# Fourth stage of a two-layer kernel: the next batch's statistics, root, norm, transposes and bias sum at later places in the batch

## The chip, the cores and the metric

One Trainium2 chip, and one of its cores. The metric is the device time of one execution in microseconds (us). "Before" is given as the median of three runs.

## The reference, cut to what matters

The reference runs four sublayers on x of 8 batches x 512 rows x 256 columns, each with a layer norm ahead of it and a residual around it. The last one is what the change touches:

```
x = x + _L0_xattn_ref(_layernorm(x), ctx, ...)      # stage a: 16-head cross attention
x = x + _L0_ffn_ref(_layernorm(x), ...)             # stage b: gated feed-forward with ternary weights
x = x + _L1_xattn_ref(ctx, _layernorm(x), mask, b)  # stage c: 8-head cross attention
x = x + _L1_ffn_ref(_layernorm(x), w1, b1, w2, b2)  # stage d: the stage of this change

def _L1_ffn_ref(x, w1, b1, w2, b2):                 # w1 256 x 1024, w2 1024 x 256
    h = gelu(x @ w1 + b1)                           # exact gelu
    return h @ w2 + b2
```

## The kernel before, in words

The four stages run one after the other, each over the 8 batches; a stage leaves its result in DRAM. The fourth stage is the function `gelu_ffn`, and nothing outside it is changed. Every large product is made in float32r with both operands split into a high and a low part, and three matmuls stand for one product (`product`, lines 2109 to 2113). The order on each engine is written out by hand, with one semaphore per kind of event; there is no planner.

One batch b of the fourth stage ("a body" below, lines 2050, 2084, 2136, 2157, 2202) goes as follows. Two buffers, picked by the batch's parity, hold the input rows x_in and the output rows xo; there is one xn (normed rows), one x_psum, one pair xT (the transposed normed rows, high and low), one pair hs (all 8 inner tiles, high and low), two h, two h_psum and two y_psum.

- **TensorE** computes 8 inner tiles m = 0 to 7 (`hidden`, 6 matmuls of 512 columns each, into h_psum[m % 2]); tile m waits until the gelu of tile m - 2 has emptied its bank. Then come the 8 transposes of the next batch (`turn_x(b + 1)`, line 2142), which wait for xn_done, and then 4 output tiles t = 0 to 3 (`output`, 24 matmuls of 256 columns each, into y_psum[t % 2]). Within output tile 0 the matmuls on part c of hs wait for the low half of inner tile c. Output tile t waits until xo of tile t - 1 has emptied its bank (`max(t - 1, 0)` tiles done).
- **ScalarE** makes each gelu from h_psum into h[m % 2]. Before gelu m it waits for h_lo, that is, until VectorE has taken the low part of inner tile m - 2 out of h[m % 2]. After the 8 gelus it copies the transposed rows of the next batch out of x_psum as the high part (`x_high`).
- **GpSimd** rounds each h to its high part hs[0] (line 2089). Behind inner tile 3 it raises the next batch's variance to the power -0.5 (`root`, line 2069), and behind all 8 it adds b2 to the next batch's input rows in place (`add_b2`, line 2073), once these have been normed.
- **VectorE** takes h minus the high part as the low part hs[1] (line 2206, "the subtraction" below). Behind inner tile 0 it stands in `statistics` for the next batch: wait for that batch's input rows, four bn_stats, four bn_aggr, add epsilon. Behind inner tile 5 it norms the next batch's rows (`normalise`, 4 instructions). Behind the 8 subtractions it makes the low part of the transposed rows (`x_low`), and then the four xo (line 2220), output tile plus input rows.
- **SyncE** waits for the four xo of batch b, stores them, and then loads the input rows of batch b + 2 into the x_in that batch b has used (lines 2052 to 2055). So the rows of batch b + 1 are asked for when batch b - 1 ends.

The last batch has no next one: its body holds the inner tiles and output tiles alone.

Of the kernel before, what the change touches and what calls it, by code (L numbers as in the profile page):

```python
# [35 lines left out]
def identity(nc, pool, ident, sem):  # L36

    nc.gpsimd.memset(ident[:, :], 0.0).then_inc(sem, 1)
    pool.wait_ge(sem, 1)
    nc.gpsimd.affine_select(out=ident[:, :], in_=ident[:, :], compare_op=ALU.not_equal, fill=1.0,  # L40
                            base=0, pattern=[[-1, P]], channel_multiplier=1).then_inc(sem, 1)


def alone(eng):

    eng.nop(nofuse=True)
# [1939 lines left out]
def gelu_ffn(nc, batches, x3, w1, b1, w2, b2, out):  # L1986
# [3 lines left out]
    def all_batches(eng, body):  # L1990

        body(0, 0, False, False)
        body(0, 1, False, False)
        with eng.Fori(1, batches // 2 - 1) as k:
            body(k, 0, False, False)
            body(k, 1, False, False)
        body(batches // 2 - 1, 0, False, True)
        body(batches // 2 - 1, 1, True, True)

    with ExitStack() as es:  # L2000
# [60 lines left out]
        @block.gpsimd  # L2061
        def _(pool):
            identity(nc, pool, ident, const_done)
            nc.gpsimd.memset(half[:, :, :], -0.5).then_inc(const_done, 1)
            pool.wait_ge(const_done, 3)

            def root(b):
                pool.wait_ge(stats_done, b + 1)
                nc.gpsimd.tensor_tensor(rstd[:, :, 0:1], mv[:, :, 1:2], half[:, :, :], ALU.pow).then_inc(rstd_done, 1)

            def add_b2(b, i):
                pool.wait_ge(xn_done, b + 1)
                nc.gpsimd.tensor_tensor(x_in[i][:, :, :], x_in[i][:, :, :], b2_all[:, :].unsqueeze(1).to_broadcast(
                    [P, QT, D]), ALU.add).then_inc(b2_added, 1)

            root(0)
            pool.wait_ge(w_loaded[0], 16)
            nc.gpsimd.tensor_scalar(w1s[0][:, :, :], w1_raw[:, :, :], 1.0, 0.0, ALU.mult, ALU.add).then_inc(w1_split, 1)
            pool.wait_ge(w_loaded[1], 16)
            nc.gpsimd.tensor_scalar(w2s[0][:, :, :], w2_raw[:, :, :], 1.0, 0.0, ALU.mult, ALU.add).then_inc(w2_split, 1)  # L2080
            pool.wait_ge(b_loaded, 16 * (FC + 1))
            add_b2(0, 0)

            def body(k, i, last, final):
                b = k * 2 + i
                for m in range(FC):
                    pool.wait_ge(gelu_done, b * FC + (m + 1))
                    alone(pool)
                    nc.gpsimd.tensor_scalar(hs[0][:, m, :], h[m % 2][:, :], 1.0, 0.0, ALU.mult, ALU.add  # L2089
                                            ).then_inc(h_hi, 1)  # L2090
                    if m == 3 and not last:
                        root(b + 1)
                if not last:
                    add_b2(b + 1, 1 - i)
            all_batches(pool, body)


        @block.tensor
        def _(pe):
            def turn_x(b):  # L2100
                pe.wait_ge(xn_done, b + 1)
                pe.wait_ge(x_lo, b)
                out_ = x_psum[:, :].rearrange("p (c t m) -> p c t m", c=DC, t=QT)
                for c in range(DC):
                    for t in range(QT):
                        mm = nc.tensor.transpose(out_[:, c, t, :], xn[:, t, c * P:(c + 1) * P], ident[:, :])  # L2106
                mm.then_inc(x_turned, 1)

            def product(out_, a, b, start, stop):

                for n, (u, w) in enumerate(((0, 0), (0, 1), (1, 0))):
                    mm = nc.tensor.matmul(out_, a[u], b[w], start=(start and n == 0), stop=(stop and n == 2))  # L2112
                return mm

            def hidden(b, m):
                pe.wait_ge(gelu_done, b * FC + max(m - 1, 0))
                for c in range(DC):
                    mm = product(h_psum[m % 2][:, :], [w[:, c, m * P:(m + 1) * P] for w in w1s],
                                 [t[:, c, :] for t in xT], c == 0, c == DC - 1)
                mm.then_inc(h_full, 1)  # L2120

            def output(b, t):
                pe.wait_ge(y_done, b * QT + max(t - 1, 0))
                for c in range(FC):
                    if t == 0:
                        pe.wait_ge(h_lo, b * FC + (c + 1))
                    mm = product(y_psum[t % 2][:, 0:D], [a[:, c, t * P:(t + 1) * P] for a in hs],
                                 [w[:, c, :] for w in w2s], c == 0, c == FC - 1)
                mm.then_inc(y_full, 1)

            pe.wait_ge(const_done, 2)
            turn_x(0)
            pe.wait_ge(w1_split, 2)
            pe.wait_ge(w2_split, 2)

            def body(k, i, last, final):
                b = k * 2 + i
                pe.wait_ge(x_lo, b + 1)
                for m in range(FC):
                    hidden(b, m)  # L2140
                if not last:
                    turn_x(b + 1)
                for t in range(QT):
                    output(b, t)
            all_batches(pe, body)


# [21 lines left out]
        @block.vector  # L2169
        def _(dve):  # L2170
            def statistics(b, i, loads):
                dve.wait_ge(x_loaded[i], loads * 16)
                for t in range(QT):
                    nc.vector.bn_stats(stats[:, t, :], x_in[i][:, t, :]).then_inc(chain, 1)  # L2174
                dve.wait_ge(chain, b * (2 * QT) + QT)
                alone(dve)
                for t in range(QT):
                    nc.vector.bn_aggr(mv[:, t, :], stats[:, t, :]).then_inc(chain, 1)  # L2178
                dve.wait_ge(chain, b * (2 * QT) + 2 * QT)
                nc.vector.tensor_scalar(mv[:, :, 1:2], mv[:, :, 1:2], 1e-5, None, ALU.add).then_inc(stats_done, 1)  # L2180

            def normalise(b, i):
                dve.wait_ge(rstd_done, b + 1)
                for t in range(QT):
                    ins = nc.vector.tensor_scalar(xn[:, t, :], x_in[i][:, t, :], mv[:, t, 0:1], rstd[:, t, :],  # L2185
                                                  ALU.subtract, ALU.mult)
                ins.then_inc(xn_done, 1)

            def x_low(b):
                dve.wait_ge(x_hi, b + 1)  # L2190
                nc.vector.tensor_tensor(xT[1][:, :, :], x_psum[:, :].rearrange("p (c m) -> p c m", c=DC),  # L2191
                                        xT[0][:, :, :].bitcast(F32), ALU.subtract).then_inc(x_lo, 1)

            statistics(0, 0, 1)
            normalise(0, 0)
            for raw, parts, done in ((w1_raw, w1s, w1_split), (w2_raw, w2s, w2_split)):
                dve.wait_ge(done, 1)
                nc.vector.tensor_tensor(parts[1][:, :, :], raw[:, :, :], parts[0][:, :, :].bitcast(F32), ALU.subtract  # L2198
                                        ).then_inc(done, 1)
            x_low(0)  # L2200

            def body(k, i, last, final):
                b = k * 2 + i
                for m in range(FC):
                    dve.wait_ge(h_hi, b * FC + (m + 1))
                    nc.vector.tensor_tensor(hs[1][:, m, :], h[m % 2][:, :], hs[0][:, m, :].bitcast(F32), ALU.subtract  # L2206
                                            ).then_inc(h_lo, 1)
                    if not last:
                        if m == 0:
                            statistics(b + 1, 1 - i, k + (i + 1))  # L2210
                        if m == 5:
                            normalise(b + 1, 1 - i)
                if not last:
                    x_low(b + 1)
                dve.wait_ge(b2_added, b + 1)
                for t in range(QT):
                    dve.wait_ge(y_full, b * QT + (t + 1))
                    if t == 0:
                        dve.wait_ge(stored[i], k * 16)
                    nc.vector.tensor_tensor(xo[i][:, t, :], y_psum[t % 2][:, 0:D], x_in[i][:, t, :], ALU.add  # L2220
                                            ).then_inc(y_done, 1)
            all_batches(dve, body)


# [30 lines left out]
```

## Time and profile before

| | |
|---|---|
| median of 3 runs | 3764.7 us (3764.45 to 3771.76) |
| the profiled execution's own time | 3765.37 us |
| its span, first to last instruction | 3763.3 us |
| TensorE's share of the span that is busy | 91% |
| fourth stage: first inner matmul to last xo | 3536.3 to 3759.9 us |
| granted TensorE clock over the span, mean share of full speed | 0.964 |

The profile is one execution. Times in it count from the first instruction. A row of the timeline gives start, duration, engine, line and what is written from what; in square brackets stands how long the engine was idle before the instruction and what released it. Instructions of one kind that follow each other may be merged into one row (x4). Matmuls are pipelined: the distance between starts is what one costs. The mean clock of a stretch is given as a share of full speed, so 0.50 throughout is the lower level, 1.2 GHz, and 1.00 the upper, 2.4 GHz.

### The profile page before, as it was taken

To read this page: it belongs to the slowest core of one execution; us is meant where nothing else is said; L and a number is where in the kernel's file an instruction comes from. 1 tells how busy PE (TensorE), PEld (TensorE's weight loads), DVE (VectorE), ACT (ScalarE), POOL (GpSimd) and SP (SyncE) were. 2 spreads that over 40 slices of the span, in tenths; PEclk is the share of its full clock that TensorE was granted. 3 is DMA by queue.
4 is the path that set the end of the run, shared out by engine and by line. 5 is a ranking of instruction groups with operands and counts; after the bars stand their busy time and mean duration, and the time that the engine had idled before them with its cause. 6 is when DMAs were issued, how large, how long until landed. Compare 5 with 4: busy or idle time off the path is not lost. (4 is left out here: it accounts for less than half of the span.)

```text
span 3763.3 us, 62205 instructions
## 1 busy us (share of the span) xinstructions
PE 3442.5 (91%) x21714; PEld 2535.1 (67%) x21730; DVE 2231.4 (59%) x4481; ACT 1772.9 (47%) x2718; POOL 855.0 (23%) x1016
## 2 busy tenths in 40 slices
PE   7999999999999999999999999995554899999688
PEld 6887887778788778778878877784232444444477
DVE  4554656455456555546546564553796777876354
ACT  3554545455445445445545453552443566666221
POOL 2111211211121121112112112111011355555432
PEclk8999999999999999999999999998787899999899
DMA  4232213223222312222322132221013444542111
GB/s 115 64 83 57 70 48 93 55 66 89 62 52 69 93 49 69 81 55 64 83 64 70 48 93 52 66 66 67 23 56 103 122 124 127 131 112 68 52 34 34
DMA packets 261604, 275.52 MB, mean 73 GB/s; under 512 B 33888, under 2 KB 189920, under 8 KB 261344
## 3 DMA queue, kind: packets, MB, share of 16 engines
q1 hardware_dynamic: 260768, 271.36, 27.4%
q8 instruction: 152, 2.49, 0.3%
q10 hardware_dynamic: 576, 0.79, 0.1%
q14 instruction: 108, 0.88, 0.1%
HBM read 116.86 MB, written 16.78 MB: 36 GB/s over the span
## 5 line engine op out<-in xcount | busy, mean ns | idle before, releaser
L820 DVE CUSTOM_DVE_ANT_0 a_scored<-a_slot,a_zero 128x1024 f32<-128x1024 f32 x512 | 624.6, 1220 | 445.6 <-PE a_slot L555 411.5
L745 ACT ACTIVATE a_probs<-a_scored,a_bias 128x1024 f32<-128x1024 f32 x512 | 591.4, 1155 | 472.1 <-DVE a_bias L824 464.2
L566 PE MATMUL a_tb<-a_ident,a_probs 128*128 128x128 f32 x4096 | 532.6, 273 | 4.5 <-DVE a_pt L830 4.2
L566 PEld LDWEIGHTS a_tb<-a_ident,a_probs 128*128 128x128 f32 x4096 | 476.6, 141 | 73.9 <-DVE a_pt L830 6.7
L584 PE MATMUL a_pv<-a_pt,a_v 128*64 128x256 f32 x4096 | 515.9, 391 | 0.0
L830 DVE COPY a_pt<-a_tb 128x512 f32<-128x512 f32 x512 | 350.0, 684 | 182.3 <-PE a_tb L566 180.3
L751 ACT COPY a_pt<-a_tb 128x512 f32<-128x512 f32 x512 | 299.6, 585 | 232.0 <-PE a_tb L566 219.7
L584 PEld LDWEIGHTS a_pv<-a_pt,a_v 128*64 128x64 f32 x4096 | 288.6, 137 | 143.6 <-issue 65.8
L1820 ACT ACTIVATE c_pT<-c_slot,c_pen_key 128x1024 f32<-128x1024 f32 x256 | 284.9, 1114 | 206.2 <-PE c_slot L1731 202.9
L1634 POOL TENSOR_TENSOR c_ps<-c_pT 128x512 f32<-128x512 f32 x256 | 322.0, 1288 | 259.8 <-ACT c_pT L1820 259.8
L1924 DVE CUSTOM_DVE_ANT_0 c_plain<-c_slot,c_penalty 128x1024 f32<-128x1024 f32 x256 | 306.7, 1221 | 111.1 <-PE c_slot L1686 109.9
L365 POOL TENSOR_SCALAR a_wkh<-a_wk_raw 128x512 fp32r<-128x512 f32 x64 | 39.7, 620 | 1371.6 <-PE a_bank L458 1365.0
L456 PE MATMUL a_bank<-a_wvh,a_cTh 128*128 128x256 f32 x1024 | 301.2, 294 | 0.0
L457 PE MATMUL a_bank<-a_wvl,a_cTh 128*128 128x256 f32 x1024 | 289.5, 283 | 0.0
L458 PE MATMUL a_bank<-a_wvh,a_cTl 128*128 128x256 f32 x1024 | 289.3, 283 | 0.0
L456 PE MATMUL a_bank<-a_cTh,a_wkh 128*128 128x512 f32 x512 | 218.8, 427 | 12.5 <-DVE a_kl L851 12.0
L555 PE MATMUL a_slot<-a_kst,a_qs0h 128*128 128x512 f32 x512 | 214.4, 419 | 0.5 <-DVE a_rowmax L820 0.5
L456 PEld LDWEIGHTS a_bank<-a_wvh,a_cTh 128*128 128x128 f32 x1024 | 195.4, 191 | 24.6 <-issue 24.6
L851 DVE TENSOR_TENSOR a_kl<-a_bank,a_kh 128x512 fp32r<-128x512 f32 x128 | 88.5, 692 | 206.8 <-ACT a_kh L712 206.8
L555 PE MATMUL a_slot<-a_kst,a_qs1h 128*128 128x512 f32 x512 | 209.6, 409 | 0.0
L458 PE MATMUL a_bank<-a_cTh,a_wkl 128*128 128x512 f32 x512 | 202.2, 395 | 0.0
L555 PE MATMUL a_slot<-a_kst,a_qs1l 128*128 128x512 f32 x512 | 201.5, 393 | 0.0
(253 smaller groups left out, 6144.7 us busy)
## 6 DMA issues: line engine op xcount, KB each, us to landing
a_kst<-a_kh SPq DMA_DIRECT2D x256, 128.0 KB, 2.3
a_kst<-a_kl SPq DMA_DIRECT2D x256, 128.0 KB, 2.3
a_ctx_in<-in_ctx SPq DMA_DIRECT2D x32, 512.0 KB, 4.6
a_wk_raw<-in_L_xattn_Wkv SPq DMA_DIRECT2D x64, 256.0 KB, 2.9
a_wv_raw<-in_L_xattn_Wkv SPq DMA_DIRECT2D x32, 512.0 KB, 4.8
c_kT<-c_kh SPq DMA_DIRECT2D x128, 128.0 KB, 2.4
a_wq_raw<-in_L_xattn_Wq SPq DMA_DIRECT2D x64, 128.0 KB, 2.9
a_qs0h<-a_qs0h SPq DMA_DIRECT2D x64, 128.0 KB, 2.3
```

The lines of the kernel that those rows point to most:

```text
L456: nc.tensor.matmul(out, a[0], b[0], start=start, stop=False)
L457: nc.tensor.matmul(out, a[0], b[1], start=False, stop=False)
L458: return nc.tensor.matmul(out, a[1], b[0], start=False, stop=stop)
L555: mm = nc.tensor.matmul(slot[i][:, cols], qs[par][w][:, e, t * P:(t + 1) * P], kst[par][e][:, cols], start=(w == 0), stop=(w == 1))
L566: mm = nc.tensor.transpose(tb[k][:, j * P:(j + 1) * P], p[s % 2][:, m:m + P], ident[:, :])
L584: mm = nc.tensor.matmul(pv[e * DH:(e + 1) * DH, h, :], v[:, k, col:col + DH], pt[h][:, e, k, :], start=(k == 0), stop=(k == MT - 1))
L745: nc.scalar.activation(p[s % 2][:, :], scored[s % 2][:, :], ACT.Exp, bias=bias[par][:, s:s + 1], scale=SCALE, accum_out=dsum[par][:, s:s + ...
L751: nc.scalar.copy(pt[h][:, e, 0:4, t * P:(t + 1) * P], tb[0][:, :].rearrange("p (k q) -> p k q", k=4)).then_inc(tb_free[0], 1)
L820: nc.vector.tensor_tensor_reduce(scored[s % 2][:, :], src[:, :], zero[:, 0:1].to_broadcast([P, M]), 1.0, LEAST, ALU.add, ALU.max, rowmax[: ...
L830: nc.vector.tensor_copy(pt[h][:, e, 4:8, t * P:(t + 1) * P], tb[1][:, :].rearrange("p (k q) -> p k q", k=4)).then_inc(tb_free[1], 1)
L1634: ins = nc.gpsimd.tensor_tensor(ps[j % 2][:, e, :], pT[(c - 1) % RING][:, e, :], pT[c % RING][:, e, :], ALU.add)
L1924: nc.vector.tensor_tensor_reduce(plain[s % 2][:, :], src[:, :], penalty[:, :], 1.0, -BIG, ALU.add, ALU.max, top[X % 2][:, e, t:t + 1]).the ...
```

## The change

On GpSimd the next batch's root moves from behind inner tile 3 to behind inner tile 7. On TensorE the next batch's 8 transposes move from ahead of output tile 0 to behind it. On VectorE the next batch's statistics move from behind inner tile 0 to behind inner tile 3, its norm from behind inner tile 5 to behind inner tile 7, and its x_low from ahead of the xo of output tile 0 to behind it. The bias sum add_b2 keeps its place in GpSimd's program; it waits for the norm, and so comes after it. The numbers of instructions and of DMAs stay as they are.

```diff
@@ gpsimd
                     nc.gpsimd.tensor_scalar(hs[0][:, m, :], h[m % 2][:, :], 1.0, 0.0, ALU.mult, ALU.add
                                             ).then_inc(h_hi, 1)
-                    if m == 3 and not last:
-                        root(b + 1)
                 if not last:
+                    root(b + 1)
                     add_b2(b + 1, 1 - i)
@@ tensor
                 for m in range(FC):
                     hidden(b, m)
-                if not last:
-                    turn_x(b + 1)
                 for t in range(QT):
                     output(b, t)
+                    if t == 0 and not last:
+                        turn_x(b + 1)
@@ vector
-                    if not last:
-                        if m == 0:
-                            statistics(b + 1, 1 - i, k + (i + 1))
-                        if m == 5:
-                            normalise(b + 1, 1 - i)
+                    if m == 3 and not last:
+                        statistics(b + 1, 1 - i, k + (i + 1))
                 if not last:
-                    x_low(b + 1)
+                    normalise(b + 1, 1 - i)
                 dve.wait_ge(b2_added, b + 1)
                 for t in range(QT):
...
                     nc.vector.tensor_tensor(xo[i][:, t, :], y_psum[t % 2][:, 0:D], x_in[i][:, t, :], ALU.add
                                             ).then_inc(y_done, 1)
+                    if t == 0 and not last:
+                        x_low(b + 1)
```

## Rows read from the trace of the kernel before

**Rows 1.** Waits, from 3530 us on: waiting line, releaser, us in total, times, longest.
```profile
ACT d_h L2162 <- DVE d_hsl L2206: 24.6, 8, 3.8
DVE d_stats L2174 <- DMA d_x_in<-x: 12.0, 6, 2.2
```

**Rows 2.** Chain that ended last, part in batch 4: start, us, engine, tile, line.
```profile
3651.53 0.44 DVE d_xo L2220
...
3652.72 4.38 DMA d_x_in<-x
...
3659.93 0.70 ACT d_h L2162
```

**Rows 3.** Timeline of TensorE, batch 1's first matmul, then batch 4.
```profile
3564.71 0.39 PE L2112 MATMUL d_ph<-d_xTh,d_w1h 128*128 128x512 f32 x1
...
3651.33 0.39 PE L2112 MATMUL d_ph<-d_xTh,d_w1h 128*128 128x512 f32 x1
...
3660.68 0.50 PE L2112 MATMUL d_ph<-d_xTh,d_w1h 128*128 128x512 f32 x1 [2.18 <-ACT d_h L2162]
...
3666.85 1.09 PE L2106 MATMUL d_px<-d_ident,d_xn 128*128 128x128 f32 x8 [1.71 <-DVE d_xn L2185]
3667.70 0.36 PE L2112 MATMUL d_py<-d_w2h,d_hsh 128*128 128x256 f32 x1
...
3679.19 0.39 PE L2112 MATMUL d_ph<-d_xTh,d_w1h 128*128 128x512 f32 x1
```

**Rows 4.** Timeline of TensorE, POOL and DVE, the last batch.
```profile
3736.65 0.40 PE L2112 MATMUL d_ph<-d_xTh,d_w1h 128*128 128x512 f32 x1
...
3748.89 0.62 POOL L2089 TENSOR_SCALAR d_hsh<-d_h 128x512 fp32r<-128x512 f32 x1 [0.78 <-ACT d_h L2162]
...
3739.75 0.69 DVE L2206 TENSOR_TENSOR d_hsl<-d_h,d_hsh 128x512 fp32r<-128x512 f32 x1 [2.48 <-POOL d_hsh L2089]
...
3749.55 0.69 DVE L2206 TENSOR_TENSOR d_hsl<-d_h,d_hsh 128x512 fp32r<-128x512 f32 x1 [0.71 <-POOL d_hsh L2089]
...
3759.44 0.42 DVE L2220 TENSOR_TENSOR d_xo<-d_py,d_x_in 128x256 f32<-128x256 f32 x1 [2.40 <-PE d_py L2112]
```

**Rows 5.** Timeline of DVE and TensorE, batch 0 (its next rows had landed).
```profile
3541.33 0.50 PE L2112 MATMUL d_ph<-d_xTh,d_w1h 128*128 128x512 f32 x1 [0.40 <-ACT d_h L2162]
...
3542.09 0.69 DVE L2206 TENSOR_TENSOR d_hsl<-d_h,d_hsh 128x512 fp32r<-128x512 f32 x1 [6.02 <-POOL d_hsh L2089]
...
3544.69 1.28 DVE L2206 TENSOR_TENSOR d_hsl<-d_h,d_hsh 128x512 fp32r<-128x512 f32 x2
```

**Rows 6.** Timeline of POOL and DVE, batch 4; the norm of batch 3; one bias sum.
```profile
3661.36 1.02 POOL L2069 TENSOR_TENSOR d_rstd<-d_mv,d_half 128x4 f32<-128x4 f32 x1
...
3663.22 0.96 POOL L2089 TENSOR_SCALAR d_hsh<-d_h 128x512 fp32r<-128x512 f32 x1 [0.24 <-ACT d_h L2162]
...
3663.01 0.69 DVE L2206 TENSOR_TENSOR d_hsl<-d_h,d_hsh 128x512 fp32r<-128x512 f32 x1 [0.89 <-POOL d_hsh L2089]
...
3636.65 1.68 DVE L2185 TENSOR_SCALAR d_xn<-d_x_in,d_mv,d_rstd 128x256 f32<-128x256 f32 x4
...
3666.88 2.76 POOL L2073 TENSOR_TENSOR d_x_in<-d_x_in,d_b_all 128x1024 f32<-128x1024 f32 x1 [0.23 <-DVE d_xn L2185]
...
3666.72 3.48 DVE L2206 TENSOR_TENSOR d_hsl<-d_h,d_hsh 128x512 fp32r<-128x512 f32 x2
3670.12 1.21 DVE L2191 TENSOR_TENSOR d_xTl<-d_px,d_xTh 128x1024 fp32r<-128x1024 f32 x1
...
3528.55 4.24 POOL L2073 TENSOR_TENSOR d_x_in<-d_x_in,d_b_all 128x1024 f32<-128x1024 f32 x1 [0.30 <-DVE d_xn L2185]
```

**Rows 7.** Windows: stretch, its us, busy by engine, then clock, DMA share, GB/s.
```profile
3574.00:3575.00 1.00, 1.00 (x2) 0.82 (x3) 0.25 (x1) 0.55 (x1) 0.90 (x2) 0.50 0.00 0
3577.00:3578.00 1.00, 1.00 (x5) 0.79 (x5) 0.02 (x1) 0.65 (x1) 0.20 (x1) 0.84 0.00 0
...
3651.70:3679.60 27.90, 24.01 (x154) 20.98 (x153) 14.02 (x27) 6.43 (x9) 9.16 (x10) 1.00 0.12 38
```

## The prediction

> **What bounds the kernel now.** I read the waits of the fourth stage first, then the chain, then each engine's timeline for one middle batch and for the last one, and the clock last. The waits name two that lead to TensorE [rows 1]: VectorE waits for the next batch's rows in 6 batches (12.0 us), and ScalarE's gelu waits for the subtraction in 8 places (24.6 us). The chain joins them [rows 2]: the last xo of batch 3 starts at 3651.53, the load is under way at 3652.72 and lands 4.38 us later, at 3657.10; only then do the statistics run, then the subtraction behind them, and the gelu that needs it starts at 3659.93. The reader is to see that VectorE stands in a wait for a DMA with the subtraction of inner tile 1 queued behind it.
>
> TensorE's own view of batch 4 [rows 3]: it starts at 3651.33 and the next batch at 3679.19, 27.86 us. Without waits, the last batch shows what the same products cost [rows 4]: first matmul 3736.65, last xo starts at 3759.44, 22.79 us; an xo starts 0.20 us behind TensorE's end (batch 3's last at 3651.53 [rows 2], against 3651.33), so 22.59 us: 11.20 for 8 inner tiles (48 matmuls, 0.233 us apart, as in the timeline all through them), and 11.39 for 4 output tiles, 2.85 each. The difference is 5.27 us: 2.35 lost ahead of inner tile 5 (five tiles end at 3651.33 + 7.0 = 3658.33, the sixth starts at 3660.68), about 1.95 ahead of the transposes, 0.85 for the transposes (3666.85 to 3667.70), 0.1 of restart.
>
> Batches 1 to 6 together take 3736.65 - 3564.71 = 171.94 us, 28.66 each [rows 3, 4]. That is 0.8 more than batch 4, and the clock shows why: batch 4 ran at 1.00 throughout, while in batch 1 the clock stood at 0.50 from about 3574 on and was back by the end of 3577 [rows 7], right behind the wait for the gelu. Five of the six batches have such a stretch of some 3.4 us, always behind that wait, none behind the wait at the transposes.
>
> **The change part by part.** Time runs from a batch's first inner matmul.
>
> *Statistics from m = 0 to m = 3.* In the last batch the subtraction of tile m starts at 3.10 + 1.4m (3739.75 and 3749.55 in [rows 4]). That of tile 3 ends at 7.30 + 0.69 = 7.99. The load lands at 5.77 in batch 4 [rows 2, 3]; the longest wait of the six, 2.2 us from 3.79 on [rows 1], puts the latest at about 6.0. SyncE's commands don't move, and what starts them, the last xo, keeps its place at 0.2 to 0.6. So the wait for the DMA goes, with 2 us to spare. The 9 instructions stay: batch 0, whose rows were there, has 2.60 us between two starts of the subtraction with the statistics between them [rows 5]. That puts the subtraction of tile 4 at 9.90 where 8.70 was due. Who waits: the gelu of tile 6 wants to start at 10.0 and gets its buffer at about 10.65. TensorE is not held by that, as inner tile 7 needs only gelu 5 (due to end at 9.29). So all 8 inner tiles run in 11.20.
>
> *What the late gelu 6 does next.* Its subtraction comes at 12.15 to 12.84, and the high part of tile 7 is due at 12.24. In batch 4 a high part that began 0.21 us into a subtraction took 0.96 us where 0.62 is usual, and ended 0.48 behind the subtraction [rows 6]. Likewise here it ends at 13.3, not at 12.86, and the subtraction of tile 7 at 14.0. The bound on the good side is that it isn't held: 12.86 and 13.6. I take 13.3, since the order is that of the row. Output tile 0 needs the part at 11.20 + 7 x 0.354 = 13.68, so it ends at about 14.45 instead of 14.05.
>
> *Root from behind tile 3 to behind tile 7.* One instruction of 1.02 us [rows 6]; it now runs from 13.3 to 14.35, with nothing to hide it but output tile 0. Its old place, between the high parts of tiles 3 and 4, is worth nothing on the path.
>
> *Norm behind m = 7.* It waits for the root: 14.4 to 16.1, by 1.68 us for the four in batch 3, the least disturbed [rows 6].
>
> *Transposes behind output tile 0.* TensorE arrives at 14.45 and waits for the norm until about 16.15, that is 1.7 us. What was late before is still late: this wait has about the length of the one it replaces (1.71 [rows 3]). The transposes keep their 0.85.
>
> *What comes behind.* Output tiles 1 to 3: 3 x 2.85 = 8.55. They hide x_high and x_low (1.21 for the second [rows 6], and not more for the first), which the next batch's inner tile 0 needs; without that cover they would add some 2.4 us. add_b2, 2.4 to 2.8 us [rows 6], runs from 16.1 to 18.9 beside xo 0 and the transposes. If xo 0 were held to its end as the subtraction of tile 7 was in batch 4 (two of them took 3.48 us together [rows 6]), it would end at 19.3; TensorE wants y_psum 0 back at 17.0 + 2.85 = 19.85. Both ends, free and held, cost nothing; the cover is output tile 1. What goes with it is the stall of up to 1 us inside output tile 0 that the held subtraction of tile 7 gave some batches.
>
> *The sum.* 11.20 + 3.25 (output tile 0 with its stall) + 1.7 + 0.85 + 8.55 = 25.5 us for a batch with a next one. With the high part of tile 7 not held it is 25.0. Batch 0 has lost time to the first gelu and a cold clock that the change doesn't touch; its waitless start would be 3541.33 - 2.8 = 3538.53 (inner tile 2 starts at 3541.33 [rows 5]). From there to 3736.65 is 198.1 us before; after, 7 x 25.5 = 178.5. The last batch and the other stages are as they were. Gain: 19.6 us. The profiled execution took 3765.37 us, 0.7 above the median of 3764.7; the profile's gain taken off the median gives 3745.1. I say 3745.
>
> **The clock** decides the largest unknown. In these rows it fell behind a wait of 2.1 to 2.3 us within the inner tiles, and never behind the one of 1.7 us at the transposes. The new batch has one wait of the latter kind, with up to 0.4 us of stall 0.8 us ahead of it. I take no fall, and price the other below.
>
> The Trainium skill (TensorE: Matmul & The Clock Gate, HAM oscillation) speaks against a change that leaves a wait in every batch: waits that come back between short stretches of matmuls can bring the half clock back each time. By that rule each batch pays once more behind the transposes; with no stated figure used, the price is that of rival B.
>
> **The rivals.**
> *A, the forecast:* 24.9 to 25.9 us a batch, 3742 to 3750. Chance 0.66.
> *B, the clock falls at the transposes.* Place: output tiles 1 and 2 of each batch. A stretch at 0.50 of some 3.4 us [rows 7] does half its matmuls, so 1.7 us; TensorE has no slack behind the transposes, so all of it counts. In five to seven of 7 batches: 8.5 to 12 us back, 3753.5 to 3757. For: stall and wait together are 2.1 us, and the transposes are light work. Against: batches 0 and 4 had 1.7 us and more there and kept full clock. In a few batches only, 3748 to 3753. Chance 0.17.
> *C, less is left:* the high part of tile 7 isn't held, root and norm overlap more of output tile 0, or the statistics cost less than 2.6: 24.4 to 24.9 us, 3737 to 3741. Chance 0.09.
> *D, add_b2 is held and holds xo 0.* One add_b2 took 4.24 us, beside VectorE's splits [rows 6]. From 16.1 it would end at 20.3, xo 0 at 20.9, 1.1 us behind output tile 2's need of y_psum 0: 7.7 us over seven batches, 3753. Against: VectorE has nothing there that splits. Chance 0.03. *It doesn't do what it says:* the loads land behind 7.99, or VectorE is late with the subtractions for another reason and the inner tiles stall as before; then only the stall in output tile 0 goes, 0.4 to 1 us a batch, 3758 to 3764. Chance 0.03.
> *E, slower.* One mechanism: the clock falls at the transposes and stays at 0.50 while the output tiles run. Each us at 0.50 costs 0.5 us; the gain of 2.8 us a batch is gone from 5.6 us on. For all three output tiles, 8.5 us at full clock and 17 at half, it costs 8.5 us a batch: 3745 + 59.5 = 3804. Against: in all five stretches of this stage full clock was back after some 3.4 us of matmuls. Chance 0.02.
>
> **How the numbers follow.** A measurement of this kernel can tell about 0.2%, 7.5 us, from no change, so faster means below 3757.2. A, C, D's first part and nearly all of B lie there, 0.94; within 0.2% lie the top of B and most of "doesn't do what it says", 0.04; slower is E, 0.02. The range, 3738 to 3755: the lower end takes in batches of 24.5 to 24.6 us (rival C), the upper end two thirds of B and the first part of D. What is left out is about 0.12.
>
> **What would show it.** Right: no wait of the statistics for the load; ScalarE's wait for the subtraction shrinks from 3.8 us at most to 0.7 (gelu 6); 48 inner matmuls in 11.2 us in each batch; the transposes 15.9 to 16.3 us behind the batch's start, their wait for the norm at 1.5 to 1.9 us; root at 13.3; starts of batches 25.5 us apart; mean clock 1.00 in batches 1 to 6. Wrong: stretches at 0.50 behind the transposes (B), root starting at 12.9 and batches of 25.0 or less (C), a wait of output tile 2 for xo 0 (D), a gap ahead of an inner tile, or a high part of tile 7 of 0.62 us, which would take 0.45 us a batch off my sum.

## The result and the profile after

The changed kernel takes 3744.65 us (median of four runs, 3741.13 to 3746.52), against 3765.32 for the kernel before in the same comparison: ratio 0.9943, interval 0.9931 to 0.9955. That is 20.7 us less; 3745 had been forecast. The profiled execution is the fastest of the four: 3741.13 us, 24.2 below the profiled one of the kernel before.

**Waits after**, same view and stretch as [rows 1]: waiting line, releaser, us in total, times, longest.

```profile
DVE d_xTl L2190 <- ACT d_xTh L2151: 13.3, 7, 1.9
POOL d_x_in L2073 <- DVE d_xn L2184: 10.8, 8, 1.5
ACT d_h L2161 <- DVE d_hsl L2205: 10.3, 7, 1.5
...
PE d_px L2105 <- DVE d_xn L2184: 7.5, 7, 1.1
...
DVE d_xn L2184 <- POOL d_rstd L2069: 2.2, 7, 0.3
```

No wait of the statistics for the load is left. The gelu's wait for the subtraction is down from 3.8 us at most to 1.5, of which 0.7 is the idle that ScalarE has between any two gelus. TensorE waits for the norm in all seven batches that have a next one, 1.1 us each. The first two of these waits, of x_low and of the bias sum, lie beside output tiles; TensorE waits for x_low only at the start of the stage, and for the bias sum nowhere.

**Timeline of TensorE after**, batch 4 (answers to [rows 3]): its first inner matmul, the first and two of the last matmuls of output tile 0, the transposes, the first matmul of output tile 1, the next batch.

```profile
3637.93 0.39 PE L2111 MATMUL d_ph<-d_xTh,d_w1h 128*128 128x512 f32 x1
...
3649.12 0.28 PE L2111 MATMUL d_py<-d_w2h,d_hsh 128*128 128x256 f32 x1
...
3651.98 0.39 PE L2111 MATMUL d_py<-d_w2h,d_hsh 128*128 128x256 f32 x1
...
3652.32 0.28 PE L2111 MATMUL d_py<-d_w2h,d_hsl 128*128 128x256 f32 x1
3653.67 1.09 PE L2105 MATMUL d_px<-d_ident,d_xn 128*128 128x128 f32 x8 [1.07 <-DVE d_xn L2184]
3654.52 0.36 PE L2111 MATMUL d_py<-d_w2h,d_hsh 128*128 128x256 f32 x1
...
3662.77 0.39 PE L2111 MATMUL d_ph<-d_xTh,d_w1h 128*128 128x512 f32 x1
```

Read as sums: 11.19 us for the inner tiles, 3.32 for output tile 0 with its stall (to about 3652.44, one matmul behind the last start), 1.23 from there to the transposes (the view has 1.07 of it as wait), 0.85 for the transposes, 8.25 for output tiles 1 to 3. Together 24.84 us, where batches 1 to 6 took 28.66 before.

**Timeline of VectorE and GpSimd after**, the same batch.

```profile
3645.22 0.69 DVE L2205 TENSOR_TENSOR d_hsl<-d_h,d_hsh 128x512 fp32r<-128x512 f32 x1 [0.71 <-POOL d_hsh L2089]
3645.83 1.40 DVE L2173 BATCH_NORM_STATS2 d_stats<-d_x_in 128x6 f32<-128x256 f32 x4
...
3647.92 1.28 DVE L2205 TENSOR_TENSOR d_hsl<-d_h,d_hsh 128x512 fp32r<-128x512 f32 x2
3650.19 1.74 DVE L2205 TENSOR_TENSOR d_hsl<-d_h,d_hsh 128x512 fp32r<-128x512 f32 x2 [0.99 <-POOL d_hsh L2089]
3650.19 1.14 DVE L2205 TENSOR_TENSOR d_hsl<-d_h,d_hsh 128x512 fp32r<-128x512 f32 x1 [0.99 <-POOL d_hsh L2089]
...
3652.24 1.38 DVE L2184 TENSOR_SCALAR d_xn<-d_x_in,d_mv,d_rstd 128x256 f32<-128x256 f32 x4 [0.31 <-POOL d_rstd L2069]
3653.53 0.42 DVE L2216 TENSOR_TENSOR d_xo<-d_py,d_x_in 128x256 f32<-128x256 f32 x1
3655.85 1.23 DVE L2190 TENSOR_TENSOR d_xTl<-d_px,d_xTh 128x1024 fp32r<-128x1024 f32 x1 [1.90 <-ACT d_xTh L2151]
...
3649.53 1.25 POOL L2089 TENSOR_SCALAR d_hsh<-d_h 128x512 fp32r<-128x512 f32 x2 [1.54 <-ACT d_h L2161]
3650.17 0.62 POOL L2089 TENSOR_SCALAR d_hsh<-d_h 128x512 fp32r<-128x512 f32 x1
3650.75 1.45 POOL L2069 TENSOR_TENSOR d_rstd<-d_mv,d_half 128x4 f32<-128x4 f32 x1
3653.70 2.39 POOL L2073 TENSOR_TENSOR d_x_in<-d_x_in,d_b_all 128x1024 f32<-128x1024 f32 x1 [1.50 <-DVE d_xn L2184]
```

The rows of 1.74 and 1.25 us hold two instructions each, for tiles 6 and 7; the row of 1.14 is the subtraction of tile 6 by itself, and the one of 0.62 the high part of tile 7. The statistics start right behind the subtraction of tile 3, with no idle in brackets: the rows have landed. Root ends at 3652.20, 14.3 us into the batch, and the norm follows and releases TensorE.

**Windows after**, batches 1 to 6 in one (columns as in [rows 7]): the clock, third from the end, is 1.00.

```profile
3563.40:3712.40 149.00, 142.58 (x914) 126.18 (x913) 71.22 (x156) 38.93 (x54) 52.50 (x60) 1.00 0.14 43
```

### The profile page after: what moved, and what is told of

Same layout as the page of the kernel before. It is cut to its first block and busy times, and to the rows that moved or that the text cites. A ratio compares the mean times of both kernels' runs of the same rounds, so it can differ in the third digit from the quotient of the medians.

```text
span 3739.0 us, 62205 instructions
## 1 busy us (share of the span) xinstructions
PE 3434.4 (92%) x21714; PEld 2529.7 (68%) x21730; DVE 2217.9 (59%) x4481; ACT 1774.3 (47%) x2718; POOL 855.5 (23%) x1016
```

## The experiments

Eight kernels were timed in five rounds each, four beside each other on a chip. "A batch" below is the distance between the last xo of one batch and of the next in the profiled execution, batches 1 to 6, and the last column counts the falls of the clock in it. It is one execution for each kernel: that of "norm done twice" took 3759.76 us and that of "all moved but the statistics" 3755.16, both below their medians, so other executions may have more falls. On the first chip (the four runs from "statistics alone" to "norm done twice") the kernel before took 3763.11 us, on the second 3763.22. The first row on the changed kernel is from the comparison above, with 3765.32 us before.

| | ratio to before, interval | median us | a batch, us | batches 1 to 6 with a stretch at 0.50 |
|---|---|---|---|---|
| before | | 3763 | 27.86 and 28.6 to 29.0 | 5 |
| the changed kernel | 0.9943 (0.9931 to 0.9955) | 3744.65 | 24.83 | 0 |
| statistics (and root) alone moved | 0.9989 (0.9980 to 0.9998) | 3759.12 | 26.05, then 27.5 | 5 |
| all moved but the statistics | 0.9985 (0.9976 to 0.9994) | 3757.06 | 27.0 to 27.2, once 28.6 | 1 |
| transposes behind output tile 1 | 0.9925 (0.9911 to 0.9938) | 3734.61 | 23.88 | 0 |
| norm done twice | 1.0004 (0.9995 to 1.0013) | 3764.45 | 26.1 to 29.2 | 4 |
| before, own rows | 0.9958 (0.9945 to 0.9972) | 3748.09 | 25.83 | 0 |
| split and behind tile 1 | 0.9917 (0.9903 to 0.9930) | 3731.81 | 23.4 | 0 |
| changed, split | 0.9939 (0.9926 to 0.9953) | 3740.53 | 24.73 | 0 |
| changed, again | 0.9943 (0.9930 to 0.9957) | 3742.53 | 24.83 to 25.16 | 0 |

**The load's wait taken away by itself.** The kernel before, with the statistics at their old place but of rows that have long landed.

```diff
                         if m == 0:
-                            statistics(b + 1, 1 - i, k + (i + 1))
+                            dve.wait_ge(b2_added, b + 1)
+                            statistics(b + 1, i, k + 1)
                         if m == 5:
+                            dve.wait_ge(x_loaded[1 - i], (k + (i + 1)) * 16)
                             normalise(b + 1, 1 - i)
```

> The kernel before, but the statistics behind inner tile 0 are taken from this batch's rows, which have long landed; the next batch's load is waited for ahead of its norm behind inner tile 5. The work is the same, and the norm uses another batch's mean and root, so the output is not the reference's. Theory 1 (the load's wait alone stops inner tile 5; the statistics' own 2 us at that place cost little): the stop ahead of inner tile 5 falls from 2.35 to about 0.65 us as in batch 0 before, a batch of 26.1 to 26.4 us with the clock at 1.00, 3746 to 3750, or up to 27.5 and 3757 if the clock falls behind the transposes as it did in the run with the statistics alone moved. Theory 2 (the statistics' own time does it, wherever the rows are): 27.5 to 28.7 us, 3758 to 3765.

3748.09 us, 25.83 us in every batch, clock 1.00. The time is theory 1's, the batch 0.3 us below its range: of the stop ahead of inner tile 5, expected at 0.65 us, 0.32 is left (two matmuls start 0.55 us apart there, 3622.83 and 3623.38, where 0.23 is usual). VectorE's timeline shows no idle ahead of the four bn_stats:

```profile
3593.33 0.69 DVE L2206 TENSOR_TENSOR d_hsl<-d_h,d_hsh 128x512 fp32r<-128x512 f32 x1 [2.48 <-POOL d_hsh L2089]
3593.94 1.40 DVE L2174 BATCH_NORM_STATS2 d_stats<-d_x_in 128x6 f32<-128x256 f32 x4
```

So the wait for the load was worth 28.66 - 25.83 = 2.83 us a batch: 27.86 - 25.83 = 2.03 by itself, read from batch 4, and 0.8 through the clock that fell behind it. That is as much as three quarters of the 3.83 us that the change took off a batch. Theory 2 is out.

**The statistics alone moved.** Root needs them and is put behind inner tile 5; all else is as before.

```diff
-                    if m == 3 and not last:
+                    if m == 5 and not last:
                         root(b + 1)
...
-                        if m == 0:
+                        if m == 3:
                             statistics(b + 1, 1 - i, k + (i + 1))
```

> The kernel before with the statistics behind inner tile 3 and the root, which needs them, behind inner tile 5; norm, transposes, bias sum and x_low keep the places of before. Theory 1 (all of the gain is the load's wait that leaves VectorE, and the clock that it cost; the other moves give nothing by themselves): inner tiles in 11.2 us, a wait of about 1.5 us at the transposes, a batch of about 25.0 us (24.83 in the changed kernel), 3744 to 3748 us. Theory 2 (the transposes behind output tile 0 carry half of it, since they hide the norm): the wait at the transposes and a held last subtraction together cost 1.5 us or more per batch beyond the changed kernel, 26.5 us or more, 3755 or more.

3759.12 us: only 4 us gained. The total is theory 2's, but not by its mechanism alone. The wait for the load is gone, and the wait for the norm ahead of the transposes, 1.72 us at most in the kernel before, is 2.34 us in every batch. TensorE's and VectorE's timelines, batch 1, and a window of one us behind the same wait in batch 3:

```profile
3580.88 1.09 PE L2106 MATMUL d_px<-d_ident,d_xn 128*128 128x128 f32 x8 [2.34 <-DVE d_xn L2185]
...
3578.75 2.07 DVE L2185 TENSOR_SCALAR d_xn<-d_x_in,d_mv,d_rstd 128x256 f32<-128x256 f32 x4 [0.31 <-POOL d_rstd L2069]
3580.74 3.49 DVE L2206 TENSOR_TENSOR d_hsl<-d_h,d_hsh 128x512 fp32r<-128x512 f32 x2
...
3635.00:3636.00 1.00, 1.00 (x7) 1.00 (x6) 0.56 (x1) 0.07 (x1) 1.00 (x1) 0.50 0.00 0
```

Statistics, root and norm end 13.7 us into the batch, and the old place of the transposes is at 11.2. The batch without a fall of the clock took 26.05 us, 1.8 less than batch 4 before and 1.2 more than the changed kernel's (theory 2 had 1.5 or more). So most of what the load's wait cost by itself does come back. The five others took 27.5, since the clock now fell behind the longer wait for the norm: about 1.45 us each, and this is the larger part of what is missing.

**All moved but the statistics.**

```diff
-                    if m == 3 and not last:
+                    if m == 0 and not last:
                         statistics(b + 1, 1 - i, k + (i + 1))
```

> The changed kernel with the statistics back behind inner tile 0, and all else as changed. Theory 1: the wait for the load is back and stops inner tile 5 as before by 2.3 us, the clock falls behind it again in most batches; a batch of 26.5 to 27.8 us, 3753 to 3762 us. Theory 2: the wait for the load is worth 2 us at most and the clock does not fall, as TensorE has only one wait then: 25 to 26 us, 3742 to 3750.

3757.06 us. Both waits stand in one batch, ahead of inner tile 5 and ahead of the transposes:

```profile
3625.91 0.50 PE L2111 MATMUL d_ph<-d_xTh,d_w1h 128*128 128x512 f32 x1 [2.17 <-ACT d_h L2161]
3634.34 1.09 PE L2105 MATMUL d_px<-d_ident,d_xn 128*128 128x128 f32 x8 [1.06 <-DVE d_xn L2184]
```

The mechanism is theory 1's, the clock is not: it fell in one batch of six (28.60 us against 27.0 to 27.2). The two halves of the change give 4 and 6 us, together 20: moving the statistics alone leaves a wait of 2.34 us for the norm, with the half clock behind it, and moving the rest alone leaves the wait for the load. It is not that no single wait is worth anything: the run with own rows took away the load's wait only and gained 15 us, where the statistics stayed early, the wait for the norm was 1.73 us, and the clock held.

**The norm done twice.** The changed kernel, the first pass into a scratch tile.

```diff
-                for t in range(QT):
-                    ins = nc.vector.tensor_scalar(xn[:, t, :], x_in[i][:, t, :], mv[:, t, 0:1], rstd[:, t, :],
+                for dst, t in [(d, t) for d in ((xn,) if isinstance(b, int) and b == 0 else (spare, xn)) for t in range(QT)]:
+                    ins = nc.vector.tensor_scalar(dst[:, t, :], x_in[i][:, t, :], mv[:, t, 0:1], rstd[:, t, :],
```

> The changed kernel with the norm done twice, first into a scratch tile, from batch 1 on; the output stays the reference's. It lengthens the wait at the transposes from 1.1 us by 1.4 to 2.5. Theory 1 (the clock held only because the wait at the transposes is short): at 2.5 us, and more than the waits of before behind which it fell, the clock falls to 0.50 behind the transposes for some 3.4 us in most batches, 1.4 + 1.7 = 3.1 us a batch, 3741 + 21 = 3759 to 3768. Theory 2 (the place matters, not the length): 1.4 us a batch, 3750 to 3755, clock 1.00.

3764.45 us, the whole gain gone, as theory 1 has it. Two batches show the two outcomes of the same wait, batches 1 and 2:

```profile
3582.59 1.09 PE L2105 MATMUL d_px<-d_ident,d_xn 128*128 128x128 f32 x8 [2.37 <-DVE d_xn L2184]
...
3608.72 1.92 PE L2105 MATMUL d_px<-d_ident,d_xn 128*128 128x128 f32 x8 [2.37 <-DVE d_xn L2184]
```

And the windows of one us behind the second:

```profile
3607.00:3608.00 1.00, 0.00 (x0) 0.00 (x0) 1.00 (x5) 0.00 (x0) 0.00 (x0) 1.00 0.00 0
3609.00:3610.00 1.00, 1.00 (x6) 1.00 (x5) 0.00 (x0) 0.00 (x0) 1.00 (x1) 0.50 0.00 0
```

Batches that kept the clock took 26.14 and 26.46 us, 1.3 to 1.6 over the changed kernel's. Those in which it fell took 27.75 to 28.05, another 1.6 on top, and one in which the stretch was twice as long (6.8 us) took 29.17. So at this place the length of the wait puts the clock at risk: at 2.37 us it fell in four batches of six, at 1.07 in none, and at 1.73 (own rows) in none. The length is not all of it: ahead of inner tile 5 it fell behind five of the six waits of 2.07 to 2.43 us in the kernel before, and behind one of the six of 2.00 to 2.17 with the statistics back. What makes that difference is open.

**The transposes one output tile later.**

```diff
-                    if t == 0 and not last:
+                    if t == 1 and not last:
                         turn_x(b + 1)
...
-                    if t == 0 and not last:
+                    if t == 1 and not last:
                         x_low(b + 1)
```

> The changed kernel with the transposes and x_low behind output tile 1 instead of 0. Theory 1 (what is left of TensorE's waits is the 1.1 us at the transposes, because root and norm end at 15.7 us and TensorE is there at 14.6): the norm is over 1 us before TensorE comes at 17, no wait is left, a batch of 23.6 to 23.8 us and 3733 to 3738 us. Theory 2 (x_low then ends too late for the next batch's inner tile 0, or the wait only moves): a wait of inner tile 0 for x_low of 0.5 us or more, 3740 to 3746.

3734.61 us, theory 1's time, with 23.88 us a batch just above its 23.8. The row of the transposes has no idle in it any more, and inner tile 0 doesn't wait for x_low:

```profile
3655.23 1.04 PE L2105 MATMUL d_px<-d_ident,d_xn 128*128 128x128 f32 x8
```

**The statistics in three pieces**, in the changed kernel and in the one with the later transposes.

```diff
-            def statistics(b, i, loads):
+            def statistics(b, i, loads, part=None):
...
-                for t in range(QT):
-                    nc.vector.bn_stats(stats[:, t, :], x_in[i][:, t, :]).then_inc(chain, 1)
+                for t in range(QT) if part in (None, 0, 1) else ():
+                    if part in (None, t // 2):
+                        nc.vector.bn_stats(stats[:, t, :], x_in[i][:, t, :]).then_inc(chain, 1)
+                if part in (0, 1):
+                    return
...
-                    if m == 3 and not last:
-                        statistics(b + 1, 1 - i, k + (i + 1))
+                    if m in (2, 3, 4) and not last:
+                        statistics(b + 1, 1 - i, k + (i + 1), m - 2)
```

> The changed kernel with the statistics in the same three pieces. Theory 1 (0.6 us of lateness goes through gelu 6, the high part of tile 7 and root to the norm): root starts at 12.85 and isn't held, the norm ends 0.4 to 0.7 us earlier, and the wait at the transposes falls from 1.07 by as much less the 0.4 that output tile 0 no longer loses: a batch of 24.2 to 24.5 us against 24.83, 2.5 to 4.5 us less in all. Theory 2 (the norm hangs on root's own 1.0 us and its own 1.4 alone): 24.7 to 24.9 us.

> The kernel with transposes and x_low behind output tile 1, and the statistics in three pieces: two bn_stats behind inner tile 2, two behind tile 3, the rest behind tile 4. Theory 1 (what is left, 0.4 us in output tile 0, is the late gelu 6 behind 2 us of statistics in one piece): each piece fits into the 0.7 us between two subtractions, no gelu waits for a subtraction, a batch of 23.4 to 23.5 us against 23.88, 3731 to 3733 us. Theory 2 (the first piece waits for the load at 6.0 us, or the restarts inside output tile 0 are the split's own and stay): 23.9 us or more, 3734 to 3740.

With the later transposes: 3731.81 us, 23.36 to 23.47 us a batch, 0.45 less than without the split, as theory 1 has it. This is the fastest version, 0.83% below the kernel before; 22.6 + 0.85 = 23.45 is what products and transposes cost by themselves.

In the changed kernel the split gave 24.73 us a batch against 24.83, where theory 1 had 24.2 to 24.5; by the number that is theory 2's. In all it is 3740.53 against 3742.53, a difference no larger than the spread of the second kernel (3740.42 to 3744.54). The steps, though, came as theory 1 has them: no gelu waits for a subtraction, root is not held, and the transposes start 3627.72 - 3612.41 = 15.31 us into the batch instead of 15.74. Timeline of the split kernel, first matmul of a batch taken as 0.20 ahead of the xo shown:

```profile
3612.61 0.43 DVE L2219 TENSOR_TENSOR d_xo<-d_py,d_x_in 128x256 f32<-128x256 f32 x1 [2.40 <-PE d_py L2111]
...
3618.91 0.74 DVE L2174 BATCH_NORM_STATS2 d_stats<-d_x_in 128x6 f32<-128x256 f32 x2
3619.70 0.69 DVE L2208 TENSOR_TENSOR d_hsl<-d_h,d_hsh 128x512 fp32r<-128x512 f32 x1
...
3625.23 1.02 POOL L2069 TENSOR_TENSOR d_rstd<-d_mv,d_half 128x4 f32<-128x4 f32 x1
...
3627.72 1.09 PE L2105 MATMUL d_px<-d_ident,d_xn 128*128 128x128 f32 x8 [1.05 <-DVE d_xn L2187]
```

Of the 0.43 us won at the transposes, 0.33 was lost again behind them: output tiles 1 to 3 ran at 2.83 us each here, and at 2.72 in the changed kernel's first profile (see the last section).

**The changed kernel again.**

> The changed kernel once more, beside the others on one chip. Theory 1: 24.8 us a batch, mean clock 1.00 in batches 1 to 6, 3741 to 3746 us. Theory 2 (the clock does fall behind the transposes in some executions, which is why its runs spread from 3741 to 3746): a stretch at 0.50 in at least one of batches 1 to 6.

3742.53 us, and no stretch at 0.50 in batches 1 to 6. So neither profiled execution of the changed kernel supports theory 2; that it never happens, two executions can't show. This one took 3744.25 us, 3.1 more than the first, and the timelines place the difference without the clock: the fourth stage's first inner matmul is already 2.4 us later (3538.32 against 3535.94), which comes from the stages ahead of it that the change doesn't touch, and three of the six batches take 25.15 instead of 24.83, which is 1.0.

## Why the prediction was right, and where its sizes were off

*What bounded the stage.* Right. The wait for the load is what stopped inner tile 5 (the run with own rows), and it went; the statistics behind tile 3 find their rows landed.

*The clock.* That the half clock hung on the wait within the inner tiles and would not come behind a shorter wait at the transposes held in both profiles of the changed kernel. Doubling the norm shows how near rival B was: 2.37 us of wait at the same place brought it in most batches, at 1.6 us each where rival B had 1.7. The prediction tied the fall to waits of 2.1 to 2.3 us; the kernel with the statistics back had 2.00 to 2.17 and lost the clock once in six. A wait of that length makes a fall possible, not certain. Rival E was argued against by full clock coming back after some 3.4 us each time; one stretch behind the doubled norm lasted 6.8.

The Trainium skill (TensorE: Matmul & The Clock Gate, HAM oscillation) warns that waits which come back between short stretches of matmuls can bring the half clock back each time. The traces of the two kernels whose wait at the transposes was 2.34 and 2.37 us agree for five and four batches of six; at 1.07 us, in the changed kernel, no batch shows it.

*Inner tiles*, 11.20 forecast, 11.19 measured. *Output tile 0*, 3.25 and 3.32. *Transposes*, 0.85 and 0.85.

*The late gelu 6.* It came at 10.76 us (10.65 forecast), but the instruction that was held behind it was another. This step failed. The prediction had the high part of tile 7 held by the subtraction of tile 6 and ending at 13.3. In fact the high part started 0.02 us ahead of that subtraction, took its usual 0.62 us and ended at 12.86, the prediction's own bound on the good side. The subtraction of tile 6 was held instead, 1.14 us for 0.69, and the one of tile 7 ended at 14.0 all the same, which is why output tile 0 has the stall that was forecast. Root started at 12.82, not 13.3, while that subtraction ran, and took 1.45 us where 1.02 is usual, so that it ended at 14.27, forecast 14.35. Both sums came right by luck: two holds of 0.45 and 0.43 us that the prediction didn't have stand in for the one that it had. With the statistics in pieces, gelu 6 is not late, root takes 1.02 us and the subtractions 0.69. (The 0.7 us forecast for ScalarE's wait was the lateness of gelu 6 alone, while the 3.8 us it was set against, and the 1.5 measured, hold the usual idle of 0.7 too.)

*The norm* was one of the two terms mis-sized most: 1.38 us instead of 1.68. The row it was taken from had GpSimd at work beside it; here nothing ran there. It ended at 15.7, not 16.1, and the wait at the transposes was 1.23 us, not 1.7.

*Output tiles 1 to 3* took 8.25, not 8.55, as their matmuls came 0.113 us apart instead of 0.118. Nothing in the change explains that (see the last section).

*The sum* was therefore 25.5 us a batch (its terms add up to 25.55) against 24.84. That is below forecast A (24.9 to 25.9) and inside rival C, and so are the signs: root starts at 12.82, the high part of tile 7 takes 0.62 us, the transposes start at 15.74 and not at 15.9 to 16.3, and their wait is 1.07 us by the view and not 1.5 to 1.9. In the profile the stage gained 198.1 - 174.3 = 23.8 us from batch 0 to the last, where 19.6 had been forecast. That the median came out at 3745 all the same is luck. The forecast missed the stage's gain by 4 us, the profiled execution lay 3.5 us below its median, and the repeated one shows that such microseconds lie for the most part ahead of the stage. Forecast A's times don't follow its batches either: 24.9 to 25.9 us give 3741 to 3748 by the prediction's own sum, and it says 3742 to 3750.

*Cover.* xo 0 started just before add_b2 and took its usual 0.42 us. x_low had only its first 0.24 us beside add_b2, which ended at 3656.09, and took 1.23. So rival D didn't come, and inner tile 0 didn't wait for x_low.

## What to carry to other kernels

When a wait is removed from a chain, look where the chain now ends and move its consumer there too: here either half of the move gave 4 to 6 us and both gave 20. Work for the next tile belongs in pieces no longer than the gap between two of the engine's regular instructions, and its consumer one tile later than seems enough; here both together added no work and gave 11 us more (3742.53 to 3731.81). In this kernel a wait of TensorE of 2.0 us or more had to be priced with what it does to the clock, about 1.5 us where TensorE has no slack behind it, and one of up to 1.7 us had not.

## What the runs showed of the hardware

The same 256-column matmuls at clock 1.00 ran at two paces, 2.72 and 2.83 us per output tile. In the repeated run both stand in one execution of one program, behind the same wait of 1.07 us. The last two xo of batches 2 and 3, with VectorE's wait for TensorE ahead of each:

```profile
3613.24 0.42 DVE L2216 TENSOR_TENSOR d_xo<-d_py,d_x_in 128x256 f32<-128x256 f32 x1 [2.40 <-PE d_py L2111]
3616.06 0.43 DVE L2216 TENSOR_TENSOR d_xo<-d_py,d_x_in 128x256 f32<-128x256 f32 x1 [2.40 <-PE d_py L2111]
...
3638.19 0.42 DVE L2216 TENSOR_TENSOR d_xo<-d_py,d_x_in 128x256 f32<-128x256 f32 x1 [2.29 <-PE d_py L2111]
3640.91 0.42 DVE L2216 TENSOR_TENSOR d_xo<-d_py,d_x_in 128x256 f32<-128x256 f32 x1 [2.30 <-PE d_py L2111]
```

What picks the pace was not found; it is worth 0.3 us a batch here.

The norm of four tensor_scalar took 1.38 us with GpSimd idle, 1.67 to 1.97 in the kernel before beside one high part of GpSimd or parts of two, and 2.07 beside two whole ones. The subtraction, with both inputs in SBUF, took up to 2.9 us instead of 0.69 beside GpSimd's bias sum. Beside a high part, the one that started later was held in the rows shown: the high part, 0.96 us for 0.62, when it started 0.21 us into a subtraction [rows 6], and the subtraction, 1.14 us for 0.69, when it started 0.02 us into a high part. An xo, with one input in PSUM, took its usual 0.42 us wholly within a bias sum of usual length (transposes behind output tile 1, batch 4):

```profile
3653.67 2.40 POOL L2073 TENSOR_TENSOR d_x_in<-d_x_in,d_b_all 128x1024 f32<-128x1024 f32 x1 [1.50 <-DVE d_xn L2184]
...
3655.43 0.42 DVE L2216 TENSOR_TENSOR d_xo<-d_py,d_x_in 128x256 f32<-128x256 f32 x1 [1.51 <-PE d_py L2111]
```

The Trainium skill (SBUF — State Buffer, Who interferes with whom) says that a VectorE instruction contends with GpSimd when it has two SBUF inputs or runs in a mode that uses both ports, and otherwise not. The traces agree for the subtraction and for the xo; whether the norm's stretch is that mode no run here shows.
